# Cross-attention and routed FFN on one core: scores from the raw rows, and the residual turned back into PSUM

## The edit

The rows are no longer normalised ahead of the scores: raw x is turned and multiplied. The row's mean falls out, since `wqT` and the gate weights are centred, and the row's deviation goes into the scale of the exponential, per row, which is why `nsmax` is multiplied by that scale too. The query bias, which would then be scaled too, is added ahead as deviation times (bias times key): `c_at` holds bias times keys, `bias_blocks` puts it on a block diagonal, `stdT` holds the deviations turned, and one matmul with a depth of 4 per batch (`add_bias`) adds it to the four score tiles. The raw rows' gate logits, which the same matmul gives, are kept in `xg` and added by VectorE in the router. The residual is put into PSUM by turning `xT` back (128 columns), not by the matmul of `x_sb` with the identity. `bv` is loaded broadcast over 77 partitions and added as the values leave PSUM. The order of the loads, of TensorE's work and of ScalarE's evictions changes with it; `b1T` is turned and copied after the attention.

```diff
-            sp.dma_start(x_sb[:, 0, :, 0:D], x_dram[0]).then_inc(x_loaded[0], 16)
-            sp.dma_start(x_sb[:, 1, :, 0:D], x_dram[1]).then_inc(x_loaded[1], 16)
+            sp.dma_start(x_sb[:, 0], x_dram[0]).then_inc(x_loaded[0], 16)
             sp.dma_start(bk_sb[:, :], bk.rearrange("(d a) -> d a", a=1)).then_inc(bk_loaded, 16)
-            sp.dma_start(bq_sb[:, :], bq.rearrange("(d a) -> d a", a=1)).then_inc(bq_loaded, 16)
+            sp.dma_start(x_sb[:, 1], x_dram[1]).then_inc(x_loaded[1], 16)
             sp.dma_start(gw_sb[:, :], gate_w).then_inc(gw_loaded, 16)
             sp.dma_start(bv_col[:, :], bv.rearrange("(d a) -> d a", a=1)).then_inc(bv_col_loaded, 16)
-            sp.dma_start(bv_sb[:, :], bv.rearrange("(a d) -> a d", a=1)).then_inc(wv_loaded, 16)
+            sp.dma_start(bv_wide[:, 0:D], bv.rearrange("(a d) -> a d", a=1).to_broadcast([SKV, D])).then_inc(bv_wide_loaded, 16)
...
+            act.dma_start(bq_sb[:, :], bq.rearrange("(d a) -> d a", a=1)).then_inc(bq_loaded, 16)
             act.dma_start(wv_sb[:, :], Wv).then_inc(wv_loaded, 16)
...
-            act.wait_ge(bq_loaded, 16)
-            act.mul(bq_share[:, :], bq_sb[:, :], 1.0 / D).then_inc(bq_share_ready, 1)
+            def evict_pair(b, h, to, banks, rows_n, done, ready):
+                act.wait_ge(done, 2 * b + h + 1)
+                act.copy(to[:, b, 2 * h:2 * h + 2], banks[b][h][0:rows_n, 0:2 * P]
+                         .rearrange("p (i q) -> p i q", i=2)).then_inc(ready, 1)
+            def evict_stdT(b):
+                act.wait_ge(stdT_ps, b + 1)
+                act.copy(stdT[:, b, :], stdT_at(b)).then_inc(stdT_ready, 1)
             act.wait_ge(kT_ps, 1)
             act.wait_ge(bk_loaded, 16)
             act.activation(kT[:, :, :], bank[2][:, 0:B * SKV].rearrange("p (b s) -> p b s", b=B), ACT.Identity,
                            bias=bk_sb[:, 0:1]).then_inc(kT_ready, 1)
-            act.wait_ge(bq_share_ready, 1)
+            evict_pair(0, 0, xT, xT_bank, P, xT_ps, xT_ready)
             act.wait_ge(wqT_ps, 1)
-            act.activation(wqT[:, :], bank[1][:, 0:P], ACT.Identity, bias=bq_share[:, 0:1]).then_inc(wqT_ready, 1)
-            def evict_pairs(b, to, banks, rows_n, done, ready):
-                for h in range(I // 2):
-                    act.wait_ge(done, 2 * b + h + 1)
-                    act.copy(to[:, b, 2 * h:2 * h + 2], banks[b][h][0:rows_n, 0:2 * P]
-                             .rearrange("p (i q) -> p i q", i=2)).then_inc(ready, 1)
-            def normalize(b):
-                act.wait_ge(x_loaded[b], 16)
-                act.wait_ge(shift_ready, b + 1)
-                for i in range(ACT_XN):
-                    t = b * I + i
-                    act.activation(xn[:, b, i], x_sb[:, b, i, 0:D], ACT.Identity, bias=shift[:, t:t + 1],
-                                   scale=rstd[:, t:t + 1]).then_inc(act_xn_ready, 1)
-            normalize(0)
+            act.copy(wqT[:, :], bank[1][:, 0:P]).then_inc(wqT_ready, 1)
+            evict_pair(0, 1, xT, xT_bank, P, xT_ps, xT_ready)
             act.wait_ge(sw_ps, 1)
             act.copy(score_w[:, :, 0:SKV], bank[3][:, 0:B * SKV].rearrange("p (b s) -> p b s", b=B)).then_inc(
                 score_w_ready, 1)
-            evict_pairs(0, xT, xT_bank, P, xT_ps, xT_ready)
-            normalize(1)
+            evict_pair(1, 0, xT, xT_bank, P, xT_ps, xT_ready)
+            evict_pair(1, 1, xT, xT_bank, P, xT_ps, xT_ready)
+            evict_stdT(0)
             act.wait_ge(vT_ps, 1)
             act.wait_ge(bv_col_loaded, 16)
             act.activation(vT[:, :, :], bank[2][:, 0:B * SKV].rearrange("p (b s) -> p b s", b=B), ACT.Identity,
                            bias=bv_col[:, 0:1]).then_inc(vT_ready, 1)
-            evict_pairs(1, xT, xT_bank, P, xT_ps, xT_ready)
+            evict_stdT(1)
...
-                    act.activation(p_sb[:, b, i], s_tile(b, i, SKV), ACT.Exp, bias=nsmax[:, b, i:i + 1], scale=SCALE,
+                    act.activation(p_sb[:, b, i], s_tile(b, i, SKV), ACT.Exp, bias=nsmax[:, b, i:i + 1],
+                                   scale=exp_scale[:, b * I + i:b * I + i + 1],
                                    accum_out=ssum[:, b, i:i + 1]).then_inc(p_ready, 1)
...
+            act.wait_ge(b1T_ps, 1)
+            act.copy(b1T[:, :, :], b1T_at.rearrange("p (e c) -> p e c", c=C)).then_inc(b1T_ready, 1)
...
-            def row_shift(b):
+            def deviation(b):
                 ts = slice(b * I, (b + 1) * I)
                 dve.wait_ge(rstd_ready, b + 1)
-                step(dve.tensor_tensor(mean_n[:, ts], mv[:, ts, 0], rstd[:, ts], ALU.mult))
-                settled()
-                dve.tensor_scalar(shift[:, ts], mean_n[:, ts], -1.0, 1.0, ALU.mult, ALU.add).then_inc(shift_ready, 1)
-            def normalize(t):
-                dve.tensor_scalar(xn[:, t // I, t % I], x_sb[:, t // I, t % I, 0:D], rstd[:, t:t + 1], shift[:, t:t + 1],
-                                  ALU.mult, ALU.add).then_inc(dve_xn_ready, 1)
+                dve.tensor_tensor(std[:, ts], varp[:, ts], rstd[:, ts], ALU.mult).then_inc(std_ready, 1)
+                return step(dve.tensor_scalar(exp_scale[:, ts], rstd[:, ts], SCALE, None, ALU.mult))
             dve.memset(warm[:, :], 0.0).then_inc(warm_ready, 1)
-            for b in range(B):
-                dve.wait_ge(x_loaded[b], 16)
-                variance(lambda i: x_sb[:, b, i, 0:D], b, stats, mv, varp)
-            row_shift(0)
-            dve.wait_ge(shift_ready, 1)
-            for t in range(ACT_XN, I):
-                normalize(t)
+            dve.wait_ge(x_loaded[0], 16)
+            variance(lambda i: x_sb[:, 0, i], 0, stats, mv, varp)
+            dve.wait_ge(bq_loaded, 16)
+            dve.tensor_copy(bq_wide[:, :], bq_sb[:, 0:1].to_broadcast([P, I])).then_inc(bq_wide_ready, 1)
+            dve.wait_ge(x_loaded[1], 16)
+            variance(lambda i: x_sb[:, 1, i], 1, stats, mv, varp)
             dve.wait_ge(gwc_ps, 1)
-            dve.tensor_copy(score_w[:, :, SKV:], over_t(bank[4][:, 0:E], B)).then_inc(gwc_ready, 1)
-            row_shift(1)
-            std_at = step(dve.tensor_tensor(std[:, :], varp[:, :], rstd[:, :], ALU.mult))
-            dve.wait_ge(shift_ready, 2)
-            for t in range(I + ACT_XN, T):
-                normalize(t)
+            dve.tensor_copy(score_w[:, :, SKV:], over_t(gwc_at, B)).then_inc(gwc_ready, 1)
+            scale_at = [deviation(0)]
+            dve.wait_ge(ident_ready, 1)
+            dve.wait_ge(c_ps, 1)
+            dve.tensor_tensor(bias_blocks[:, :, :, :],
+                              c_at.rearrange("i (b s) -> i b s", b=B).unsqueeze(2).to_broadcast([I, B, I, SKV]),
+                              ident[0:I, 0:I].unsqueeze(1).unsqueeze(3).to_broadcast([I, B, I, SKV]),
+                              ALU.mult).then_inc(bias_blocks_ready, 1)
+            scale_at.append(deviation(1))
             def row_max(b):
                 dve.wait_ge(s_ps, b + 1)
-                step(dve.tensor_reduce(smax[:, b], s_bank[b][:, 0:I * (SKV + E)].rearrange(
-                    "p (i s) -> p i s", i=I)[:, :, 0:SKV], AX_X, ALU.max))
-                settled(std_at)
-                dve.tensor_tensor(x_sb[:, b, :, D:], s_bank[b][:, 0:I * (SKV + E)].rearrange(
-                    "p (i s) -> p i s", i=I)[:, :, SKV:], over_e(std[:, b * I:(b + 1) * I]), ALU.mult).then_inc(xg_ready, 1)
-                settled()
-                dve.tensor_scalar(nsmax[:, b], smax[:, b], -SCALE, None, ALU.mult).then_inc(max_ready, 1)
+                max_at = step(dve.tensor_reduce(smax[:, b], s_bank[b][:, 0:I * (SKV + E)].rearrange(
+                    "p (i s) -> p i s", i=I)[:, :, 0:SKV], AX_X, ALU.max, negate=True))
+                step(dve.tensor_copy(xg[:, b], s_bank[b][:, 0:I * (SKV + E)].rearrange(
+                    "p (i s) -> p i s", i=I)[:, :, SKV:]))
+                settled(max(max_at, scale_at[b]))
+                dve.tensor_tensor(nsmax[:, b], smax[:, b], exp_scale[:, b * I:(b + 1) * I], ALU.mult).then_inc(max_ready, 1)
...
             dve.wait_ge(v_ps, 1)
-            dve.tensor_copy(v_sb[:, :, :], bank[3][0:SKV, 0:B * EXT].rearrange("p (b d) -> p b d", b=B))
-            dve.tensor_copy(b1T[:, :, :], bank[3][:, B * EXT:B * EXT + E * C].rearrange("p (e c) -> p e c", c=C)).then_inc(v_ready, 1)
+            dve.wait_ge(bv_wide_loaded, 16)
+            dve.wait_ge(bv_pad_ready, 1)
+            dve.tensor_tensor(v_sb[:, :, :], bank[3][0:SKV, 0:B * EXT].rearrange("p (b d) -> p b d", b=B),
+                              over_t(bv_wide[:, :], B), ALU.add).then_inc(v_ready, 1)
             softmax(1)
...
+            def raw_logits(b):
                 dve.wait_ge(x1_ready, 2 * (b + 1))
+                return step(dve.tensor_tensor(zx[:, b * I:(b + 1) * I, :], rows[:, b, :, D:EXT], xg[:, b], ALU.add))
+            def normalized_logits(b, zx_at):
                 dve.wait_ge(rstd_ready, B + b + 1)
+                settled(zx_at)
```

(140 more changed lines are left out.)

## The computation

```python
# x (2, 512, 128), ctx (2, 77, 128), 8 experts, hidden 512, all float32
Q = layernorm(x) @ Wq + bq;  K = ctx @ Wk + bk;  V = ctx @ Wv + bv
x = x + softmax(Q K^T / sqrt(128)) @ V
n = layernorm(x)
scores = softmax(n @ gate_w + gate_b);  two best experts of each token
# of the two, the one that comes last in expert order sets the token's row:
out = x + relu((n * weight) @ w1[e] + b1[e]) @ w2[e] + b2[e]
```

## Baseline

| | before |
|---|---|
| timed runs, us | 60.23, 60.98, 62.2 (median 60.98) |
| span of the profiled execution, us | 60.2 (the timed run nearest to it: 60.23) |
| mean granted TensorE clock | 0.948 |
| busy: PE, DVE, ACT, POOL, us | 47.8, 33.2, 23.7, 28.9 |
| TensorE busy from 12 to 18 us | 6.00 of 6.00 us |
| TensorE busy from 18 to 33 us | 13.46 of 15.00 us |

### One profiled run, no edit

How to read it: one execution, slowest core, us unless ns; L and a number is a source line. 1 busy time by engine, 2 the same in 40 slices (tenths; PEclk the granted TensorE clock), 3 DMA queues, 4 the chain that set the end, 5 groups by cost and what they waited for, 6 DMA issues and landing times.

```text
span 60.2 us, 1445 instructions
## 1 busy us (share of the span) xinstructions
PE 47.8 (79%) x456; PEld 44.9 (75%) x456; DVE 33.2 (55%) x187; ACT 23.7 (39%) x85; POOL 28.9 (48%) x53
## 2 busy tenths in 40 slices
PE   2999779999999999968779990999999911997000
PEld 2999568979999979967758990999999901996000
DVE  0027994469388998998053762966668530053000
ACT  4501476598275980780414440542355310210000
POOL 5602692000009402916767777677777666000740
PEclk9999999999999999999999999999999997559955
DMA  0494499999999930400225987988411111100010
GB/s 0 137 314 85 112 328 337 294 357 346 325 298 345 303 85 13 22 0 0 44 50 100 332 104 198 305 221 263 86 48 49 54 44 41 40 0 11 26 49 0
DMA packets 12819, 8.68 MB, mean 144 GB/s; under 512 B 2970, under 2 KB 11097, under 8 KB 12807
## 3 DMA queue, kind: packets, MB, share of 16 engines
q1 hardware_dynamic: 11570, 7.02, 42.6%
q0 software_dynamic: 640, 1.23, 8.0%
q10 hardware_dynamic: 597, 0.28, 1.6%
HBM read 7.43 MB, written 1.22 MB: 144 GB/s over the span
## 4 chain that ended last, share of the span: by engine, by line
PE 40%; DVE 16%; DMA 14%; issue 12%; POOL 10%; SPq 1%; POOLq 1%; ACT 1%; DVEq 0%; ACTq 0%
PE bank L1016 11%; PE bank L1003 11%; DMA gat<-token_rows,src_row 7%; DMA x_sb<-in_x 7%; POOL gat L348 6%; PE bank L938 3%; PE bank L895 3%; POOL out L353 2%; PE bank L881 2%; POOL rstd L314 2%; DVE top_at L651 2%; PE bank L944 2%; PE bank L994 1%; PE bank L930 1%; DVE stats L534 1%
## 5 line engine op out<-in xcount | busy, mean ns | idle before, releaser
L353 POOL DMA_INDIRECT out<-y_sb,dst_row x10 | 9.9, 993 | 7.8 <-DVE y_sb L799 5.6
L853 PE MATMUL bank<-ones_bf 128*128 128x128 bf16 x164 | 11.9, 240 | 1.2 <-POOL ones_bf L294 1.2
L853 PEld LDWEIGHTS bank<-ones_bf 128*128 128x128 bf16 x164 | 11.2, 109 | 1.2 <-POOL ones_bf L294 1.2
L348 POOL DMA_INDIRECT gat<-token_rows,src_row x10 | 9.8, 978 | 4.5 <-issue 2.7
L314 POOL TENSOR_TENSOR rstd<-varp,half 128x4 f32<-128x4 f32 x4 | 4.1, 1027 | 12.4 <-DVE varp L617 8.8
L1016 PE MATMUL bank<-w_sb,hT 128*128 128x128 f32 x56 | 7.8, 280 | 0.0
L1003 PE MATMUL bank<-xsT,w_sb 128*128 128x128 f32 x56 | 7.3, 277 | 0.5 <-ACT xsT L471 0.5
L471 ACT COPY xsT<-bank 128x128 f32<-128x128 f32 x10 | 2.7, 266 | 12.6 <-PE bank L994 11.1
L1003 PEld LDWEIGHTS bank<-xsT,w_sb 128*128 128x128 f32 x56 | 6.8, 193 | 0.7 <-ACT xsT L471 0.7
L1016 PEld LDWEIGHTS bank<-w_sb,hT 128*128 128x128 f32 x56 | 6.9, 191 | 0.1
L777 DVE TENSOR_SCALAR xs<-gat 128x128 f32<-128x128 f32 x9 | 3.6, 405 | 4.9 <-DMA gat<-token_rows,src_row 4.7
(11 more groups left out here) (156 smaller groups left out, 84.2 us busy)
## 6 DMA issues: line engine op xcount, KB each, us to landing
w_sb<-in_L_ffn_w SPq DMA_DIRECT2D x7, 256.0 KB, 7.2
w_more<-in_L_ffn_w SPq DMA_DIRECT2D x6, 256.0 KB
w_sb<-in_L_ffn_w SPq DMA_DIRECT2D x1, 1024.0 KB, 8.4
w_sb<-in_L_ffn_w SPq DMA_DIRECT2D x1, 768.0 KB, 4.7
token_rows<-rows SPq DMA_DIRECT2D x2, 272.0 KB, 4.7
x_sb<-in_x SPq DMA_DIRECT2D x2, 256.0 KB, 3.8
b_wide<-in_L_ffn_b SPq DMA_DIRECT2D x1, 448.0 KB, 7.8
b_more<-in_L_ffn_b SPq DMA_DIRECT2D x3, 64.0 KB
```

The lines of the kernel that those rows point to most:

```text
L348: pool.indirect_dma_start(gat[:, j, :], None, rows_dram, bass.IndirectOffsetOnAxis(src_row[:, j:j + 1], 0)).then_inc(gathered[j % RING], 16)
L353: pool.indirect_dma_start(out_dram, bass.IndirectOffsetOnAxis(dst_row[:, j:j + 1], 0), y_sb[:, j, :], None, bounds_check=N - 1, oob_is_err ...
L853: pe.matmul(to[:, 0:P], ones_bf[:, :], ones_bf[:, :], start=True, stop=True)
```

## Expected

It took one chain, mainly TensorE's queue up to the attention's end, as the bound. Second variance's power 0.5 us sooner, router 0.1 us more, sum given as 0.5 us less: likeliest 60.4 us, range 59.3 to 61.5.

## On the chip

The changed kernel takes 62.56 us (median of four runs, 61.97 to 62.97) against 61.59 us of the kernel before (four runs, 60.23 to 63.38). The ratio of the compared runs is 1.04, with a 95% interval of 1.0244 to 1.0555: slower by over 2%. The comparison leaves out runs that it takes for disturbed, which is why the ratio stands above that of the two medians (1.016).

A forecast was written before the change was run, and what follows sets the result against it.

The forecast's parts named there:

- the queue's work hardly shrinks; the gain is mainly the earlier start: TensorE's queue up to the attention's end: some 1.7 us removed, nearly as much added; first scores near 8.6 instead of 9.61.
- the first batch's gain is kept: Attention: the first batch's runs ahead of the second batch's turns; last attention matmul expected about 0.4 us sooner.
- The sum: TensorE's queue savings and additions, the earlier start and the router's extra addition, together forecast as 0.5 us less.
- the power of the second variance: Power step on GpSimd after the attention, ahead of the router: expected about 0.5 us sooner.
- The first scores: Start of the attention scores: near 8.6 instead of 9.61 us, as raw rows are turned while weights are still prepared.
- the first row maximum: First batch's row maximum over its scores: expected near 10.5 instead of 11.10 us.
- the second: Second batch's row maximum: near 12.7 instead of 12.06 us, its bias matmul standing behind vT and the values.
- The bias matmuls: Two added TensorE matmuls with 308 columns ahead of the softmax: 0.6 to 0.7 us each, 1.3 us for both.
- The residual's eight turns: TensorE's residual by identity, 1.12 + 0.93 us, becomes eight plain turns of 128 columns, about 1.1 us.
- The way it could end slower: First exponentials wait for the bias pieces, second batch's later maximum delays the end: about 61.8 us; over 2% slower 0.09.
- one more addition: Router: one extra addition, expected to cost about 0.1 us.

## Looking back

### Why the prediction was wrong

It forecast 60.4 us, 0.5 us less than before and most likely no difference of over 2%; measured were 62.56 us and a ratio of 1.04 (1.0244 to 1.0555).

**The main cause.** In the changed kernel the exponentials on ScalarE, not TensorE's queue, set the attention's end. The first one could start 0.67 us before it does (its row maximum is ready at 11.34 us, it starts at 12.01, behind two copies in ScalarE's own order), and each takes 0.40 instead of 0.30 us, because its scale is now read per row. With the constant scale put back alone (which leaves the deviation out of the exponential) the attention ended 0.37 us sooner; with only the order changed (the second deviation and the second bias matmul earlier, the copy of `vT` given to VectorE), 0.61; with both, 0.91. That is nearly all of the 0.95 us by which the attention ends later than before, counted from the matmul of query weights and keys. Another 0.44 us is lost in the router.

**The step that failed** is "the queue's work hardly shrinks; the gain is mainly the earlier start" together with "the first batch's gain is kept". The sum took 1.7 us out of TensorE's queue, put 1.9 us in, and counted on a start 1.0 us earlier, as if TensorE stayed the limit. It forecast the attention's end 0.4 us sooner; it came 0.82 us later on the trace's own clock (18.81 instead of 17.99 us). The exponential's new operand had no term in the sum, and ScalarE's copies ahead of the first exponential, in the order the diff shows, were not held against the time of the first maximum. (The prediction's own terms, 0.5 us sooner at the power of the second variance and 0.1 us more in the router, also add up to 0.4 us and not to its 0.5.)

**What was right.** The first scores were forecast near 8.6 us and started at 8.38; the first row maximum near 10.5, measured 10.67; the second near 12.7, measured 12.97. The bias matmuls were estimated at 0.6 to 0.7 us each; the one on the chain took 0.71. The residual's eight turns were taken at 1.1 us and were 1.07 us of busy time.

**The way it could end slower**, that the exponentials wait for the bias pieces and the second batch's late maximum delays the end, was given 61.8 us, and slower by over 2% a chance of 0.09. It held for a part: with the bias term left out, the attention ended 1.47 us sooner, 0.52 us ahead of the kernel before. But with the bias in place, a better order and the constant scale were enough to bring the attention's end back level with the kernel before (10.80 against 10.76 us after the matmul of query weights and keys). Either of the two closes the gap alone, so the causes act together: the bias term eats the whole earlier start, and the exponentials turn that into a loss.

**The router** was given 0.1 us for "one more addition". It lost 0.44 us between the attention's end and the compare of the chosen expert. Leaving the two additions out gave back 0.32. Beside the other 0.12 stands an idle stretch on VectorE (0.26 us in the changed kernel, 0.22 without the additions) for which the trace shows no wait; its cause was not found.

**How far this explains the time.** The traces put the first gather 1.26 us later (28.89 instead of 27.63), and the median of the four runs rose by 0.97 us. The ratio of 1.04 stands for more, about 2.4 us of 60. The kernel before has executions at a granted clock of 0.98 to 0.99 (59.0 to 60.6 us in five of 15 runs), while the changed kernel's four ran at 0.950 to 0.964. Seven of those 15 runs, at 0.948 to 0.960, had a median of 61.57 us, 0.99 below the changed kernel's. I therefore put about 1.0 to 1.4 us down to the change; whether it also makes the lower clock more frequent is open. The changed kernel with only its order altered ran at 0.985 to 0.988 in all four runs, so the change's matmuls don't exclude the higher one.

By whole times the cause above accounts for a part only. With the new order and the constant scale together the ratio was 1.0223 (1.0117 to 1.0329) instead of 1.04, some 1.1 us of 60 less, which fits the 0.98 us gained at the first gather. But what that ratio leaves, about 1.3 us, is more than the 0.41 us by which the first gather then still came later than before. Where the other 0.9 us lies no run shows; the two ratios also rest on different runs of the kernel before.

The Trainium skill, on the page "ScalarE: Activation LUTs", section "What ACT_TABLE_LOAD costs", states that each operand of an activation that is read as one value per partition adds about 93 ns. The traces agree: 0.40 us from one exponential to the next instead of 0.30 in the changed kernel, and 0.39 in the kernel before when nothing but the scale's place was changed.

### What to carry to other kernels

When work is taken from the engine that is the limit, make the sum again for the engine that comes next in the chain: here ScalarE's eight exponentials, with what stands ahead of them in ScalarE's own order and what each costs with its new operands. An operand that moves from a constant to a value per row is a cost per instruction, and the same cost was worth 0.14 us where TensorE had other work and 0.37 us where it hadn't. A correction that must be added ahead of a softmax can delay what stands behind it by its whole chain (product, spread, turn, copy, matmul), not by its matmul alone: here the first row maximum came 1.51 us sooner without it, and its matmul took 0.71 us.

### What the runs showed of the hardware

The time of one and the same kernel goes with the granted clock of its execution in the main: of 15 runs of the kernel before, one took 59.02 us at 0.993, one 61.57 at 0.948 and one 63.05 at 0.927, though one took 60.57 at 0.984 and one 60.37 at 0.957. The trace of the kernel before shows one place where that comes from. Behind the last stall, in which TensorE stands idle for 2.52 us and the trace shows no releaser, the eight first-layer matmuls take 2.04 us, where they take 0.89 ahead of it. The chain of the kernel before (start us, duration us, what) and its clock by slices:

```profile
46.54 0.89 PE bank L1003 x8
...
48.44 2.52 issue
50.96 2.04 PE bank L1003 x8
```

```profile
PEclk9999999999999999999999999999999997559955
```

In the kernel before with its scale read from memory, the stall was 2.24 us and the matmuls behind it took 1.14; the same two views:

```profile
46.98 0.89 PE bank L1005 x8
...
48.87 2.24 issue
51.11 1.14 PE bank L1005 x8
```

```profile
PEclk9999999999999999999999999999999999999985
```

In the first the clock falls to about half (the 5 in the row, so near the lower of its levels, 1.2 GHz) after the stall; in the second it stays at the upper level, 2.4 GHz, until nearly the end. On these eight matmuls alone that is 0.90 us, nearly as much as the whole change, so the stages were read from the traces and not from the times alone. The profiled execution of the changed kernel has the fall too (a stall of 2.36 us, then a granted clock of 0.50 from 54 to 56 us).

The matmul of query weights and keys, from which the stages are counted, started between 6.72 and 7.93 us in the six traces of the changed kernel and of its five altered forms, whose edits all lie behind that matmul. So the first stages alone differ by over 1 us between executions of the same instructions.
